# Macaron FFN: router coefficients through DRAM and GpSimd instead of TensorE and VectorE, an overlapped opening, and a reordered selective scan

### What is the reference?

```python
# FFN, entered twice, x += 0.5 * ffn(norm(x))
p = softmax(xn @ router)                       # 8 experts
coef = where(is_top2(p), p, 0)                 # per token and expert
h_e = silu(xn @ gate[e]) * (xn @ up[e]) * coef[:, e]      # e = 0..7, width 64
out = sum_e(h_e @ down[e]) + (silu(xn @ shared_gate) * (xn @ shared_up)) @ shared_down

# selective scan, 8 sequences of 1024 steps, 128 channels, 16 states
dt = softplus(dt_raw @ dt_w.T + dt_b)
h = exp(dt * A) * h + (dt * u) * B             # step by step
y = sum_n(h[n] * C[n]) + u * D_p
```

### What was edited?

In the FFN the selection matrix, its matmuls and the three-way split are gone. The coefficients stay in float32: TensorE turns them for a group of four blocks, ScalarE copies them out of PSUM, four transfers store them to DRAM, one row per expert, and two broadcast transfers for each block load them spread to 128 partitions, in two buffers that alternate. GpSimd multiplies them into the products, which now lie in SBUF in two sets of four. The router's chain on VectorE has 17 instructions instead of 22. Transposes, logits and coefficients have a PSUM bank each; the opening's first five transposes use five different banks, and each is issued ahead of the logits of the block before it. The coefficients of the first group are turned behind the second pair of block 0 instead of ahead of the first. In `ffn_b` the expert weights' transfers are issued from GpSimd at the start as before, and waited for at the end.

In the scan the step in which TensorE sums two states moves from state 6 to state 11 of a sequence, and the skip term from state 7 to state 14; the four additions and products of dt of the first sequence's two blocks run on VectorE instead of GpSimd.

```diff
-def stage_ffn0(k, name, w, meanwhile=None):
+def stage_ffn0(k, name, w, c_dram, meanwhile=None):
...
-    NJ = E * H // P + 1
+    NE = E * H // P
+    NJ = NE + 1
     NBLK = k.blocks
     G = 4
     GT = G * TB
+    NG = NBLK // G
     LEAD = 5
+    CB, PR = 2, 2
+    c_rows = c_dram[0:E * k.tokens // D, :].rearrange("(e r) f -> e (r f)", e=E)
...
-        xn, xtp = sb("xn", [P, 2, TB, D]), sb("xtp", [P, BLOCK])
+        xn, xtp = sb("xn", [P, 2, TB, D]), sb("xtp", [P, 2, BLOCK])
         lg, ex, oh, tmp = (sb(n, [P, GT, E]) for n in ("lg", "ex", "oh", "tmp"))
         em8 = sb("em8", [P, GT, E])
         m1 = sb("m1", [P, GT])
-        parts = sb("parts", [P, GT, 32], BF16)
-        coef_t = sb("coef_t", [P, NBLK * P], BF16)
+        coef_t = sb("coef_t", [TB * E, NG, BLOCK])
+        coef = sb("coef", [P, CB, NE, BLOCK])
         silu = sb("silu", [P, 2, BLOCK])
-        prod = sb("prod", [P, 2, BLOCK])
+        prod = sb("prod", [P, PR, NE, BLOCK])
         hid = sb("hid", [P, 2, NJ, BLOCK])
         ps = k.ps
-        DOWN, SHARED = 6, 7
+        COEF, LOGITS, DOWN, TURN = 4, 5, 6, 7
+        opening = (TURN, 0, 1, 2, 3)
...
+        def turn_bank(m):
+            return opening[m] if isinstance(m, int) and m < LEAD else TURN
+
+        def logits_bank(m):
+            return COEF if isinstance(m, int) and m < LEAD and m % 2 else LOGITS
...
-                sp.dma_start(sel[:], w["sel"].rearrange("p (a b) -> p a b", b=P)).then_inc(w_in, 16)
-                sp.dma_start(wd[:, 0:NJ - 1, :], w["ed"].rearrange("e d h -> (e d) h").rearrange("(c p) n -> p c n", p=P)).then_inc(w_dn, 16)
-                sp.dma_start(wd[:, NJ - 1, :], w["sd"]).then_inc(w_dn, 16)
+                sp.dma_start(wd[:, 0:NE, :], w["ed"].rearrange("e d h -> (e d) h").rearrange("(c p) n -> p c n", p=P)).then_inc(w_dn, 16)
+                sp.dma_start(wd[:, NE, :], w["sd"]).then_inc(w_dn, 16)
+                for g in range(NG):
+                    group = c_rows[:, g * GT * P:(g + 1) * GT * P].rearrange("e (b t p) -> e b t p", t=TB, p=P)
+                    sp.wait_ge(coef_sb, g + 1)
+                    for t in range(TB):
+                        sp.dma_start(group[:, :, t, :], coef_t[t * E:(t + 1) * E, g, :].rearrange("e (b p) -> e b p", p=P)).then_inc(c_stored, 16)
+                    sp.wait_ge(c_stored, (g + 1) * TB * 16)
+                    for i in range(g * G, (g + 1) * G):
+                        if i >= CB:
+                            sp.wait_ge(scaled, i * NE + NE)
+                        for h in range(2):
+                            rows = c_rows.rearrange("(j h) n -> h j n", h=2)[h:h + 1, :, i * BLOCK:(i + 1) * BLOCK]
+                            sp.dma_start(coef[h * H:(h + 1) * H, i % CB, :, :], rows.broadcast_to([H, NE, BLOCK])).then_inc(coef_in[i % CB], 16)
                 sp.wait_ge(w_dn, 32)
 
-            if meanwhile is not None:
-                @block.gpsimd
-                def _(pool):
-                    pool.wait_ge(w_in, 5 * 16)
-                    meanwhile(pool)
+            @block.gpsimd
+            def _(pool):
+                if meanwhile is not None:
+                    pool.wait_ge(w_in, 4 * 16)
+                    meanwhile.load(pool)
+                pool.sem_inc(scaled, PR * NE)
+
+                def block_products(i, r, turn):
+
+                    u, c = r % 2, r % CB
+                    pool.wait_ge(coef_in[c], (turn * (G // CB) + r // CB + 1) * 32)
+                    pool.sem_inc(gate, 1)
+                    pool.wait_ge(down, i + 1)
+                    for j in range(NE):
+                        pool.wait_ge(prodded, i * NJ + j + 1 + 2)
+                        pool.tensor_tensor(hid[:, u, j, :], prod[:, u, j, :], coef[:, c, j, :], ALU.mult).then_inc(scaled, 1)
+
+                with pool.Fori(0, NG) as turn:
+                    for r in range(G):
+                        block_products(turn * G + r, r, turn)
+                if meanwhile is not None:
+                    meanwhile.loaded(pool)
...
-                    dve.wait_ge(lg_done, m + 1)
-                    dve.tensor_copy(lg[:, slot * TB:(slot + 1) * TB, :], ps[:, SHARED, 0:TB * E].rearrange("p (t e) -> p t e", e=E)).then_inc(lg_kept, 1)
+                    dve.wait_ge(lg_done, m + 1 + 2)
+                    dve.tensor_copy(lg[:, slot * TB:(slot + 1) * TB, :], ps[:, logits_bank(m), 0:TB * E].rearrange("p (t e) -> p t e", e=E)).then_inc(lg_kept, 1)
...
-                    one(dve.tensor_tensor(oh[:], oh[:], bc(m1[:]), ALU.mult))
-                    for c in range(3):
-                        part = parts[:, :, c * E:(c + 1) * E]
-                        one(dve.tensor_copy(part, oh[:]))
-                        if c < 2:
-                            one(dve.tensor_tensor(oh[:], oh[:], part, ALU.subtract))
-                    dve.sem_inc(parts_ready, 1)
+                    dve.tensor_tensor(oh[:], oh[:], bc(m1[:]), ALU.mult).then_inc(coef_ready, 1)
                     assert count[0] == STEPS
 
-                STEPS = 21
+                STEPS = 15
 
                 def products(i, u, m, slot):
 
-                    dve.wait_ge(down, i + 1)
                     for j in range(NJ):
                         b = (u + j) % 2
                         dve.wait_ge(siluq, i * NJ + j + 1)
-                        last = j == NJ - 1
-                        dve.tensor_tensor(hid[:, u, j, :] if last else prod[:, j % 2, :], silu[:, b, :], ps[:, 2 + b, :],
-                                          ALU.mult).then_inc(prodded, 1)
-                        if not last:
-                            dve.wait_ge(coefd, i * (NJ - 1) + j + 1)
-                            dve.wait_ge(prodded, i * NJ + j + 1 + 2)
-                            dve.tensor_tensor(hid[:, u, j, :], prod[:, j % 2, :], ps[:, 4 + j % 2, :], ALU.mult).then_inc(scaled, 1)
+                        if j < NE:
+                            dve.wait_ge(scaled, i * NE + j + 1)
+                            into = prod[:, u, j, :]
+                        else:
+                            dve.wait_ge(down, i + 1)
+                            into = hid[:, u, j, :]
+                        dve.tensor_tensor(into, silu[:, b, :], ps[:, 2 + b, :], ALU.mult).then_inc(prodded, 1)
...
-                chain(dve.memset(parts[:, :, 24:32], 0.0))
-                normalise(0, 0)
-                for m in range(LEAD):
-                    if m + 1 < LEAD:
-                        normalise(m + 1, (m + 1) % 2)
-                    if m < G:
-                        keep_logits(m, m)
+                for m in range(2):
+                    normalise(m, m)
+                for m in range(G):
+                    if m + 2 < LEAD:
+                        normalise(m + 2, m % 2)
+                    keep_logits(m, m)
...
-                def keep_x(m):
+                def keep_x(m, v):
                     act.wait_ge(turned, m + 3)
-                    if not (isinstance(m, int) and m == 0):
-                        act.wait_ge(lg_done, m)
-                    act.activation(xtp[:], ps[:, SHARED, :], ACT.Copy)
-                    act.activation(xt[:, bass.ds(m * BLOCK, BLOCK)], ps[:, SHARED, :], ACT.Copy).then_inc(xt_kept, 1)
+                    act.wait_ge(lg_done, m + 1)
+                    act.activation(xtp[:, v, :], ps[:, turn_bank(m), :], ACT.Copy)
+                    act.activation(xt[:, bass.ds(m * BLOCK, BLOCK)], ps[:, turn_bank(m), :], ACT.Copy).then_inc(xt_kept, 1)
 
                 def exponentials(g):
                     act.wait_ge(ex_in, g + 1)
@@ -359,56 +389,59 @@
 
                 def keep_coef(g):
                     act.wait_ge(coef_ps, g + 2)
-                    act.activation(coef_t[:, bass.ds(g * (G * P), G * P)], ps[:, SHARED, :].bitcast(BF16)[:, 0:G * P], ACT.Copy).then_inc(coef_sb, 1)
-
-                def silus(i, u, m):
+                    act.activation(coef_t[:, bass.ds(g, 1), :].rearrange("p a n -> p (a n)"), ps[0:TB * E, COEF, :], ACT.Copy).then_inc(coef_sb, 1)
+
+                def silus(i, u, m, v):
                     for j in range(NJ):
                         act.wait_ge(gated, i * NJ + j + 1)
                         act.activation(silu[:, (u + j) % 2, :], ps[:, (u + j) % 2, :], ACT.Silu).then_inc(siluq, 1)
+                        if j == 1 and isinstance(i, int) and i == 0:
+                            keep_coef(0)
                         if j == 2 and m is not None:
-                            keep_x(m)
+                            keep_x(m, v)
...
-                    pe.wait_ge(lg_kept, m + 1)
+                    if not (isinstance(m, int) and m < LEAD):
+                        pe.wait_ge(xt_kept, m)
                     for c in range(TB):
-                        last = pe.transpose(ps[:, SHARED, c * P:(c + 1) * P], xn[:, v, c, :], k.ident[:])
+                        last = pe.transpose(ps[:, turn_bank(m), c * P:(c + 1) * P], xn[:, v, c, :], k.ident[:])
...
-                def route_logits(m):
```

(130 more changed lines are left out.)

12 lines of the change are left out of this document (4 added, 8 removed).

### Where does the old version spend its time?

One profiled execution on the slowest core, in us unless ns is written; L12 is line 12 of the kernel. 1 busy time (PEld: TensorE's weight loads), 2 busy tenths in 40 slices (PEclk: granted clock), 3 DMA queues, 4 the chain that ended last, 5 costly groups with the idle time before them and its releaser, 6 DMA issues. The chain is left out here.

```text
span 2320.1 us, 34096 instructions
## 1 busy us (share of the span) xinstructions
PE 1823.6 (79%) x9120; PEld 1192.2 (51%) x9120; DVE 1509.4 (65%) x3192; ACT 964.3 (42%) x2116; POOL 813.1 (35%) x594
## 2 busy tenths in 40 slices
PE   3999957888878768868999866896449999847983
PEld 2666633333333235545666565775335665746772
DVE  5666539999999947775666566554774455674553
ACT  2332245655555437753322114553243333314551
POOL 0000028888888731102000006775001110026772
PEclk9999978999999979987999957998678999759997
DMA  3000013344444410003000020112200000201115
GB/s 101 1 0 0 1 43 137 134 140 146 137 137 136 145 34 1 0 20 90 1 0 1 15 66 27 50 50 64 61 1 1 1 0 0 61 21 44 50 49 165
DMA packets 88549, 123.56 MB, mean 53 GB/s; under 512 B 18860, under 2 KB 62984, under 8 KB 88472
## 3 DMA queue, kind: packets, MB, share of 16 engines
q1 hardware_dynamic: 69272, 94.86, 12.8%
q0 software_dynamic: 10608, 23.50, 3.7%
q10 hardware_dynamic: 8592, 4.26, 0.6%
HBM read 100.17 MB, written 22.41 MB: 53 GB/s over the span
## 5 line engine op out<-in xcount | busy, mean ns | idle before, releaser
L794 POOL TENSOR_TENSOR scan_dec<-scan_dec,scan_c_all 128x1024 f32<-128x1024 f32 x128 | 300.6, 2356 | 87.2 <-DVE scan_dec L640 87.2
L640 DVE TENSOR_TENSOR_SCAN scan_dec<-scan_dec,ps 128x1024 f32<-128x1024 f32 x128 | 292.8, 2287 | 13.2
L855 PE MATMUL ps<-scan_dec,ident 128*128 128x512 f32 x512 | 253.1, 622 | 2.1 <-ACT Y L735 1.1
L633 DVE TENSOR_TENSOR ps<-scan_dtu,ps 128x1024 f32<-128x1024 f32 x128 | 157.4, 1230 | 48.0 <-POOL scan_dtu L784 23.4
L842 PE MATMUL ps<-scan_bc,scan_sel 128*128 128x512 bf16 x256 | 83.5, 410 | 106.8 <-DVE ps L633 103.8
L731 ACT ACTIVATE scan_dec<-scan_dt,scan_a_neg 128x1024 f32<-128x1024 f32 x128 | 144.8, 1143 | 50.5 <-PE ps L855 37.3
L855 PEld LDWEIGHTS ps<-scan_dec,ident 128*128 128x128 f32 x512 | 101.0, 199 | 96.1 <-issue 72.2
L1473 POOL TENSOR_TENSOR ffn_c_oh_no<-ffn_c_oh_hi,ffn_c_row_bf 128x576 bf16<-128x576 bf16 x8 | 16.5, 2060 | 334.7 <-DVE ffn_c_oh_hi L1437 334.7
L1956 POOL TENSOR_TENSOR attn_tp<-attn_powers,attn_feats 128x1280 f32 x14 | 32.6, 2330 | 285.8 <-PE ps L2092 285.8
L764 POOL TENSOR_TENSOR scan_rest<-scan_raw,scan_bc 128x512 f32<-128x512 f32 x15 | 17.3, 1155 | 323.8 <-ACT scan_bc L682 323.8
L367 ACT ACTIVATE ffn_b_silu<-ps 128x512 f32<-128x512 f32 x80 | 47.8, 597 | 166.8 <-PE ps L418 166.8
(11 more groups left out here) (469 smaller groups left out, 4548.5 us busy)
## 6 DMA issues: line engine op xcount, KB each, us to landing
scan_c_all<-normalised_rows SPq DMA_DIRECT2D x128, 512.0 KB, 3.7
normalised_rows<-ffn_c_xn SPq DMA_DIRECT2D x16, 256.0 KB, 2.3
ffn_c_y_in<-expert_rows SPq DMA_DIRECT2D x16, 256.0 KB, 2.8
normalised_rows<-ffn_d_xn SPq DMA_DIRECT2D x16, 256.0 KB, 2.3
ffn_d_y_in<-expert_rows SPq DMA_DIRECT2D x16, 256.0 KB, 5.2
out_x<-X ACTq DMA_DIRECT2D x16, 256.0 KB, 5.5
expert_w<-in_L_ffn_W POOLq DMA_DIRECT2D x1, 2048.0 KB, 9.5
expert_w<-in_L_ffn_W POOLq DMA_DIRECT2D x8, 256.0 KB, 8.0
```

Of the source, the lines that this page charges most:

```text
L633: dve.tensor_tensor(two(2), dtu[:, u, :], two(0), ALU.mult).then_inc(inc_done, 1)
L640: dve.tensor_tensor_scan(out=dec[:, n % RS, :], data0=dec[:, n % RS, :], data1=two(2), initial=0.0, op0=ALU.mult, op1=ALU.add).then_inc(sc ...
L794: pool.tensor_tensor(dec[:, n % RS, :], dec[:, n % RS, :], c_all[:, n % CB, :], ALU.mult).then_inc(out_done, 1)
L855: last = pe.matmul(ps[:, 4 + h, :], k.ident[:], dec[:, n % RS, h * BLOCK:(h + 1) * BLOCK], start=n == 0, stop=n == N - 1)
```

### How long did it take before?

| | before |
|---|---|
| median of 3 runs (lowest to highest) | 2323.48 us (2319.85 to 2326.43) |
| profiled execution, its own time | 2321.93 us |
| its span in the trace | 2320.1 us |
| PE busy | 1823.6 us (79%) |
| DVE busy | 1509.4 us (65%) |
| ACT busy | 964.3 us (42%) |
| POOL busy | 813.1 us (35%) |

### What was predicted before the run?

The prediction took TensorE to bound the FFN stages and VectorE the scan. It summed 28 us per FFN stage, 56 for two, with the scan's 3 and 4 us to 63: 2323.5 - 63 = 2260 us, range 2242 to 2284 us.

### Faster or slower?

Run time went down by 2.4%.

The changed kernel takes 2266.15 us (median of 4 runs, 2262.9 to 2270.18) against 2323.48 us: a ratio of 0.9755 with a 95% interval from 0.9727 to 0.9784, 57 us less. The profiled execution took 2267.13 us, its span is 2265.1 us.

What follows compares the result with a forecast made beforehand.

Steps and rivals of the forecast that it cites:

- term for the scan: In the scan, bound by VectorE: about 3 us from dt's additions and 4 us from two removed stops, 7 us in all.
- The slots: FFN blocks: spreading the coefficients holds TensorE 0.22 us behind each routed pair, four per block, 16 blocks, 14 us per stage.
- The stops at the router's chain: FFN stages: three waits of TensorE for VectorE, 1.63 us each with a smaller one behind, give 5 us back per stage.
- The opening: Start of each FFN stage: overlapped blocks follow every 3 us, not 4.5, and block 0 waits less; 6 plus 3 us.
- this leak: Start of an FFN stage: a first block may be late because its coefficients go through DRAM; no size given.
- GpSimd's products and the loads: FFN blocks: 4.6 us of multiplications and at most 7.4 us of transfers per block stay off the path, under 15 us.
- The rival in the forecast: FFN: GpSimd holds VectorE back 4.6 us per block, costing up to 147 us, about 2407 us; slower given 0.03.
- The argument against the rival: Scan: VectorE's increments beside a busy GpSimd keep an even 1.23 us, so GpSimd should not hold VectorE back.
- The four operations of dt on VectorE: Scan's opening: dt's additions on the faster engine shorten the wait of 23.4 us by about 3 us.
- The move of the double sum and the skip term: Scan: it removes two stops of 0.25 us per sequence, 4 us in all.

### Why was the prediction right, but for its term for the scan?

The forecast was 2260 us, 63 us less, with TensorE as the limit of both FFN stages; measured were 2266 us, 57 us less. The two FFN stages gave 52.9 us of it, against 56 forecast. The main cause is TensorE's own stream: small matmuls that spread the coefficients left it, and its opening and its stops for VectorE became shorter. With the small matmuls alone put back, without use, the kernel took 2287.9 us, 22 us more, and the two stages 22.6 us; with the old order of the opening alone put back, 2274.2 us, 8 more, and the stages 12.5 us. The shorter stops at the router's chain, read from a difference and not from a run of their own, give about 11. That leaves some 7 us of the stages' 52.9 which no run isolates.

Point by point:

- **The slots, the four small matmuls behind each of a block's four routed pairs, were forecast at 14 us per stage; they are worth 13.2 and 9.4 us.** In blocks where nothing else holds TensorE a slot costs 0.28 us, more than the 0.22 us of the sum, and the last blocks fell from 14.17 to 13.05 us and rose to 14.17 us with the slots back. But where the changed kernel waits for VectorE anyway, a slot put back costs 0.1 us. The sum took every slot at full value. In the second stage the run with the slots back also lost block 0's wait for its coefficients, which makes the slots look cheaper.
- **The stops at the router's chain, forecast at 5 us per stage, are confirmed.** The forecast had three stops of 1.63 us, each with a smaller one behind it. With the small matmuls back and the rest of the change in place, the stretch from the down products of block 0 to those of block 14 is 213.3 us, against 218.8 us before: 5.5 us. The first two stops fell from 1.63 to 0.28 us, the third from 1.33 to 0.17.
- **The opening, forecast at 9 us per stage for transposes that no longer wait for the logits of the block before, moved the first gate product 10.3 and 10.7 us forward.** The transposes and logits follow at 2.46 us, faster than the 3 us assumed. Part of it is lost again at block 0, whose coefficients come through DRAM: with the old opening the first gate product was 8.65 us later, the stages only 7.8 and 4.7 us longer. The forecast named this leak and gave it no price. In the second stage the down products of block 0 waited 1.63 us and then took 6.33 us instead of 4.7.
- **GpSimd's products and the loads were held to be off the path at 4.6 and 7.4 us per block; they took 5.2 and 7.9 us, and TensorE waited for them in block 0 alone.** The rival in the forecast, that GpSimd would hold VectorE back, exists in one operation. The second operation of the normalisation, with both inputs in SBUF, went from 692 to 1177 ns on average, while the products that read PSUM stayed at 685 ns. The trace lays 0.8 us of the slower ordinary blocks to it (15.16 against 14.37; two more take 15.06): there TensorE's transposes begin 0.5 us later and the pairs behind them stay late. The argument against the rival, that the scan's increments keep 1.23 us beside a busy GpSimd, speaks of an operation with one input in PSUM, and said nothing of this one. The Trainium skill (SBUF — State Buffer, "Who interferes with whom") states that a VectorE instruction with two SBUF inputs contends with a GpSimd instruction that reads SBUF, that the ports they share are an exclusive lock, and that the order of issue decides who blocks. The trace agrees: GpSimd's product behind VectorE's multiplication took 1.65 us instead of 1.27, and the addition behind that product 1.55 us instead of 0.69. It happened once more in the scan's opening, in an addition of dt on VectorE that began 0.03 us behind a GpSimd product: 1.67 us instead of 0.69. There VectorE still had to wait 0.79 us for ScalarE afterwards, so it cost nothing.
- **Whose relief it was.** Relief of VectorE by GpSimd isn't the cause: with the coefficients multiplied on VectorE instead, from the same copies in SBUF, the kernel took 2263.5 us, no different. It trades the blocked addition (ordinary blocks 14.96 us in every turn) for a last product that is up to 0.9 us late. Blocks with the router's chain took 15.1 us there, against 18.9 before, and 16.5 with GpSimd's help and the slots put back. So that stop went by what these kernels share: the shorter chain, the banks of their own, or the coefficients' products no longer standing between the pair and the next. Which of them, no run separates.
- **The scan was forecast to gain 7 us, and the profiles show 0.1.** The four operations of dt on VectorE were to bring 3 us. The first increment came 32.7 us behind the stage's start, against 33.1 us before, and with them back on GpSimd 33.65 us. From the start of ScalarE's first logarithm to the first increment they saved 2.9 us (12.2 to 9.3 us), but TensorE's matmuls ahead of that ran at the lower level. The move of the double sum and the skip term was to bring 4 us: the stretch from the first increment to the last scan is 485.7 us before and 485.5 after, and between 484 and 489 us in the five experiments, which share this code, so no gain can be told there. Even the stops of 0.25 us that it was to remove were only traded for others: the sum of VectorE's waits above 0.15 us from the second increment on is 13.5 us before and 12.1 after. The 3.0 us between the two profiles in this part lie in the gated attention, whose code is the same; there the granted clock is 0.66 instead of 0.57 in the first 20 us of the stage and 1.00 instead of 0.91 from 160 to 180 us into it. In all six kernels with the moved double sum and skip term the gated attention took 199.3 to 200.6 us, against 202.6, so this isn't the chance of one profile; why the clock comes up earlier there is open. The prediction had no term for these 3 us, and that they bring the total nearer to the forecast is luck.

The outcome and its cause were as forecast; the step that failed is the scan's term, 7 us for 0.1. In the FFN stages the slots' term was too large, 28 us for 22.6, and the openings', 18 us, stood at 21 where they arise and at 12.5 when the old order alone was put back, as part is paid back at block 0.

Open is why the scan's opening ran slow. In the kernel before and in the one with dt on GpSimd the second x projection took 1.12 us, in the other five 2.08 us, though the kernels with dt on GpSimd and on VectorE give TensorE the same work up to that point and no addition has begun. The granted clock in the 5 us around it was 0.79 with dt on GpSimd and 0.50 with it on VectorE in the changed kernel. The Trainium skill (TensorE: Matmul & The Clock Gate, "What's actually happening") says that the monitor which sets this clock runs freely and isn't reset when a kernel starts. If so, the phase may decide between the two; no run here tests it.

### What carries over to other kernels?

Price a slot freed on the limiting engine only in those blocks in which that engine waits for nothing else: here the same sixteen small matmuls were worth 1.1 us in a quiet block and under 0.5 us in one that waited for VectorE. When elementwise work goes to GpSimd, list VectorE's operations with both inputs in SBUF, since those are the ones that the trace shows to be stretched, and compare with leaving the work on VectorE: with the products placed early enough that took the same time here, 2263.5 us against 2266.2. Place such a product so that TensorE doesn't wait for it: a wait of 1.5 us cost up to 3.1, as the matmuls behind it could run slower too.

### What did the runs show of the hardware?

A short wait can cost TensorE twice. With the last coefficient product late on VectorE, TensorE waited 0.95 to 2.01 us for it 15 times in each FFN stage. Behind 7 of the first 14 waits of a stage its next 40 matmuls took 6.3 us, against 4.63 to 4.71 us elsewhere, with a granted clock of 0.66 in the 5 us around one of them against 1.00 ahead of it. Behind the other 7, with waits of 0.95 to 2.01 us too, they took 4.70 to 4.73 us, so the length of the wait alone doesn't decide. The slow groups came behind waits of 1.22 us and more. In that kernel waits and slow groups undid the whole gain (2322.3 us). The same happened once in the changed kernel, behind a wait of 1.63 us (6.33 us, granted clock 0.70), and with dt on GpSimd behind one of 2.53 us at the same place (6.33 us).

Two loads of half a megabyte each, to 64 partitions each and in flight together, took 7.9 us, one of the same size to 128 partitions 3.7 us. Per byte this is nearly the same (1 MB in 7.9 us against 0.5 MB in 3.7), so it can be read as two transfers that share one rate; whether the halves of the partitions matter wasn't tried.
